# A causal attention layer whose middle block is dissolved into its score fills

## The diff under test

The block `middle` is gone. Its projections, the values and their transposes go one half at a time through bank 7, between fills of the score steps, and the output product and the transposes of the result take that bank at new fills. The weighted values, which were 17 rows used of each 32, are read out into a tile `weighed`, with the heads' rows interleaved with the sums, and a DMA packs two groups into the 128 rows of one part of `attnT`; the output product then sums over 2 parts and not over 4. It, the sums with the residual and the normalising by the spread reciprocals come in pairs. The value product of the second piece is issued in two parts, one per key tile, behind fills 9 and 10 of a step.

The core of the diff:

```diff
...
+    SHARED = 7
...
-        wo = sb("wo", [P, G, D])
+        wo = sb("wo", [P, G // 2, D])
...
-        v = sb("v", [P, QT, HEADS, 2 * HD])
+        v = sb("v", [P, QT, HEADS, HD, 2])
...
-        spread = sb("spread", [P, 2, T])
+        spread = sb("spread", [P, T])
+        vT = sb("vT", [P, T])
...
+        weighed = sb("weighed", [P, 2, T])
+        attnT = sb("attnT", [P, G // 2, T])
...
-        def over_batches(eng, before, step, middle, after):
+        def over_batches(eng, before, step, after):
             def batch(b, last, more):
-                for g in range(2):
-                    step((b, g), (b - 1, g + 2) if last else None, last)
-                middle(b, last, more)
-                for g in range(2, 4):
-                    step((b, g), (b, g - 2), last)
+                for p in range(G):
+                    weighed = ((b - 1, p + 2) if last else None) if p < 2 else (b, p - 2)
+                    step(b, p, (b, p), weighed, last, more)
 
             before()
             batch(0, False, True)
             with eng.Fori(1, B - 1) as b:
                 batch(b, True, True)
             batch(B - 1, True, False)
-            for g in range(2, 4):
-                step(None, (B - 1, g), True)
+            for p in range(2):
+                step(B, p, None, (B - 1, p + 2), True, False)
...
-            def move_sums(b, g):
+            def pack(b, g):
 
                 hold(sp, s.av_copied, group(b, g) + 1, s.held)
-                if not (isinstance(b, int) and group(b, g) == 0):
+                first = isinstance(b, int) and group(b, g) == 0
+                if not first:
                     hold(sp, s.recip_ready, group(b, g), s.held)
-                sp.dma_start(moved[:], attnT[HD:P:2 * HD, g, :]).then_inc(s.sums_moved, 16)
+                sp.dma_start(moved[:], weighed[1:P:2 * HD, g % 2, :]).then_inc(s.sums_moved, 16)
+                if g == 0 and not first:
+                    hold(sp, s.y_ready, 2 * b, s.held)
+                row = 64 * (g % 2)
+                sp.dma_start(attnT[row:row + 64, g // 2, :], weighed[0:P:2, g % 2, :]).then_inc(packed[g % 2], 16)
...
+            def step(b, p, scored, weighed, last, more):
+                done = ((b, p - 3) if p == 3 else (b - 1, p + 1) if last else None)
+                if done:
+                    pack(*done)
+                if p:
+                    if scored:
+                        row_of_peaks(b, p - 1)
+                elif last:
+                    row_of_peaks(b - 1, 3)
+                if more and p == 1:
                     store_part(b + 1, 0)
-                if last:
-                    store_recip(b - 1, G - 1)
-                if more:
+                if done:
+                    store_recip(*done)
+                if more and p == 1:
                     store_part(b + 1, 1)
-                if last:
-                    spread_recip(b - 1, G - 1)
-                if more:
+                if done:
+                    spread_recip(*done)
+                if more and p == 2:
                     store_part(b + 1, 2)
                     store_part(b + 1, 3)
+                if p == 3 and last:
+                    keep_result(b - 1)
+                if weighed and scored:
+                    tb, tg = weighed
+                    if p < 2 or more:
+                        load_stack(tb + 1, tg)
...
+            def weigh(b, g, n, kts=None):
 
                 if n == 0:
                     wait(pe, s.av_copied, group(b, g))
+                if g % 2 == 0 and n == 0:
+                    pe.wait_ge(s.v_copied, 2 * b + g // 2 + 1)
                 pe.wait_ge(s.masked, fill(b, g, HG * (n + 1)))
-                for kt in ATT[n]:
+                for kt in kts or ATT[n]:
                     col = ATT_COL[kt]
                     for i in range(HG):
                         row = 2 * HD * i
-                        last = nc.tensor.matmul(ps[row:row + 2 * HD, 6, P * kt:T], v[:, kt, HG * g + i, :],
+                        last = nc.tensor.matmul(ps[row:row + 2 * HD, 6, P * kt:T],
+                                                v[:, kt, HG * g + i, :, :].rearrange("p d a -> p (d a)"),
...
+                if kts != (1,):
+                    last.then_inc(s.av_ready, 1)
+
+            def project(b, q, half, bank):
+                for n, (a, x) in enumerate((a, x) for c in range(DC) for a, x in split_products(
+                        wh[:, q, c, P * half:P * half + P], wl[:, q, c, P * half:P * half + P],
+                        keep.xTh[:, c, ds(b * T, T)], keep.xTl[:, c, ds(b * T, T)])):
+                    last = nc.tensor.matmul(ps[:, bank, :], a, x, start=n == 0, stop=n == 3 * DC - 1)
                 last.then_inc(s.proj_ready, 1)
 
...
-
...
+            def values(b, half):
+                for n, (a, x) in enumerate((a, x) for c in range(DC) for a, x in split_products(
+                        wh[:, 2, c, P * half:P * half + P], wl[:, 2, c, P * half:P * half + P],
+                        keep.xTh[:, c, ds(b * T, T)], keep.xTl[:, c, ds(b * T, T)])):
+                    last = nc.tensor.matmul(ps[:, SHARED, :], a, x, start=n == 0, stop=n == 3 * DC - 1)
+                last.then_inc(s.v_ready, 1)
+
...
+
+            def outputs(b, pair):
+                pe.wait_ge(s.attn_ready, 2 * (b + 1))
+                for t in range(2):
+                    at = P * (2 * pair + t)
+                    for c in range(G // 2):
+                        last = nc.tensor.matmul(ps[:, SHARED, D * t:D * t + D], attnT[:, c, at:at + P], wo[:, c, :],
+                                                start=c == 0, stop=c == G // 2 - 1)
...
+            def shared_bank(b, p, f, scored, last, more):
+                if p == 0:
+                    if f == 2 and last:
+                        peak_rows(b - 1, 3)
+                    if f == 4 and more:
+                        wait(pe, s.peaks_copied, group(b, 0))
+                        project(b + 1, 0, 0, SHARED)
+                    if f == 7 and more:
+                        pe.wait_ge(s.proj_read, 4 * b + 5)
+                        project(b + 1, 0, 1, SHARED)
+                    if f == 10 and scored:
+                        if more:
+                            pe.wait_ge(s.proj_read, 4 * b + 6)
+                        else:
+                            pe.wait_ge(s.peaks_copied, group(b, 0))
+                        values(b, 0)
+                elif p == 1:
+                    if f == 0 and scored:
+                        values_T(b, 0)
+                    if f == 2 and scored:
+                        pe.wait_ge(s.v_copied, 2 * b + 1)
+                        peak_rows(b, 0)
+                    if f == 4 and more:
+                        pe.wait_ge(s.peaks_copied, group(b, 1))
+                        project(b + 1, 1, 0, SHARED)
+                    if f == 7 and more:
+                        pe.wait_ge(s.proj_read, 4 * b + 7)
+                        project(b + 1, 1, 1, SHARED)
+                elif p == 2:
+                    if f == 2:
+                        if more:
+                            pe.wait_ge(s.proj_read, 4 * b + 8)
+                        peak_rows(b, 1)
+                    if f == 4:
+                        pe.wait_ge(s.peaks_copied, group(b, 2))
+                        values(b, 1)
+                    if f == 6:
+                        values_T(b, 1)
+                    if f == 10 and last:
+                        pe.wait_ge(s.v_copied, 2 * b + 2)
+                        outputs(b - 1, 0)
+                else:
+                    if f == 0 and last:
+                        pe.wait_ge(s.z_ready, QT * b - 2)
+                        outputs(b - 1, 1)
+                    if f == 2:
+                        if last:
+                            pe.wait_ge(s.z_ready, QT * b)
+                        else:
+                            pe.wait_ge(s.v_copied, 2 * b + 2)
+                        peak_rows(b, 2)
+                    if f == 6 and last:
+                        pe.wait_ge(s.peaks_copied, group(b, 3))
+                        transposed(b - 1, 0)
+                    if f == 8 and last:
+                        pe.wait_ge(s.xT_lo, 2 * b - 1)
+                        transposed(b - 1, 1)
...
+                        if f == 1:
+                            if tg:
+                                weigh(tb, tg - 1, 2)
+                            elif last:
+                                weigh(b - 1, G - 1, 2)
+                        if f == 5:
+                            weigh(tb, tg, 0)
+                        if f in (9, 10):
+                            weigh(tb, tg, 1, ((1,), (3,))[f - 9])
+                    shared_bank(b, p, f, scored, last, more)
...
+            def copy_weighed(b, g):
                 act.wait_ge(s.av_ready, 3 * group(b, g) + 3)
-                if g == 0:
-                    wait(act, s.y_ready, QT * b)
```

(216 more changed lines are left out.)

174 lines of the change are left out of this document (46 added, 128 removed).

## The program it belongs to

```python
def _L1_attn_ref(x, Wq, Wk, Wv, Wo):
    B, S, _ = x.shape
    q = (x @ Wq.T).reshape(B, S, N_HEADS, HEAD_DIM).transpose(0, 2, 1, 3)
    k = (x @ Wk.T).reshape(B, S, N_HEADS, HEAD_DIM).transpose(0, 2, 1, 3)
    v = (x @ Wv.T).reshape(B, S, N_HEADS, HEAD_DIM).transpose(0, 2, 1, 3)
    q = _apply_rope(q)
    k = _apply_rope(k)
    scores = jnp.einsum('bhqd,bhkd->bhqk', q, k) / np.sqrt(HEAD_DIM).astype(np.float32)
    causal = jnp.tril(jnp.ones((S, S), dtype=bool))
    scores = jnp.where(causal, scores, -jnp.inf)
    attn = jax.nn.softmax(scores, axis=-1)
    out = jnp.einsum('bhqk,bhkd->bhqd', attn, v)
    out = out.transpose(0, 2, 1, 3).reshape(B, S, N_HEADS * HEAD_DIM)
    return out @ Wo.T
# ...
x = _layernorm(x + _L1_attn_ref(x, L1_attn_Wq, L1_attn_Wk, L1_attn_Wv, L1_attn_Wo), axis=-1)
```

## The kernel as it stood

| | us |
|---|---|
| time before, median of 3 runs | 3056.91 (3054.29 to 3067.53) |
| the profiled execution, its own time | 3058.32 |
| its span | 3056.4 |
| TensorE matmuls busy | 2584.0 (85%) |
| TensorE weight loads busy | 1934.3 (63%) |
| VectorE busy | 1668.8 (55%) |
| ScalarE busy | 1221.5 (40%) |
| GpSimd busy | 635.9 (21%) |
| mean granted TensorE clock | 0.882 |

### Its profile

The page is one execution under the profiler, slowest core; times in us unless marked ns, Lnnn a source line. Parts: engine busy times, 40 slices in busy tenths (PEclk is TensorE's granted clock), DMA queues, the critical chain, the costliest instruction groups (busy, mean ns, idle before and its releaser), DMA issues. The chain is left out here.

```text
span 3056.4 us, 43097 instructions
## 1 busy us (share of the span) xinstructions
PE 2584.0 (85%) x11984; PEld 1934.3 (63%) x11984; DVE 1668.8 (55%) x3798; ACT 1221.5 (40%) x2402; POOL 635.9 (21%) x784
## 2 busy tenths in 40 slices
PE   7788773799999975877777773899999999999997
PEld 5556552687877763444434442688778878887886
DVE  5777763466676765555555644344454445445444
ACT  3443431454555542443344441343433333343343
POOL 1112110000000001222222220233333323333332
PEclk8789886899999986567767776899999999999999
DMA  2000002654544435333333310433343334343342
GB/s 106 7 14 7 7 0 30 136 144 115 141 121 125 130 91 147 99 91 92 87 94 102 98 44 19 117 115 109 104 122 108 113 98 122 113 114 99 114 115 74
DMA packets 115762, 281.52 MB, mean 92 GB/s; under 512 B 22619, under 2 KB 23643, under 8 KB 114779
## 3 DMA queue, kind: packets, MB, share of 16 engines
q1 hardware_dynamic: 115661, 280.40, 33.9%
HBM read 241.77 MB, written 34.11 MB: 90 GB/s over the span
## 5 line engine op out<-in xcount | busy, mean ns | idle before, releaser
L1246 POOL TENSOR_TENSOR moe1e_scaled<-moe1e_silu,moe1e_share 128x512 f32<-128x512 f32 x256 | 332.4, 1298 | 715.8 <-ACT moe1e_silu L1107 715.8
L1154 DVE TENSOR_TENSOR moe1e_act<-ps,moe1e_scaled 128x512 f32<-128x512 f32 x264 | 182.5, 691 | 492.6 <-POOL moe1e_scaled L1246 492.6
L1009 PE MATMUL ps<-xT_high,moe1e_guh 128*128 128x512 f32 (+1 forms) x1056 | 413.2, 391 | 17.4 <-DVE moe1e_gul L1141 16.2
L1009 PE MATMUL ps<-xT_high,moe1e_gul 128*128 128x512 f32 (+1 forms) x1056 | 411.9, 390 | 0.0
L1009 PE MATMUL ps<-xT_low,moe1e_guh 128*128 128x512 f32 (+1 forms) x1056 | 411.8, 390 | 0.0
L1123 ACT CAST moe1e_acth<-moe1e_act 128x512 fp32r<-128x512 f32 x264 | 164.8, 624 | 478.0 <-DVE moe1e_act L1154 478.0
L1745 DVE CUSTOM_DVE_ANT_0 ps<-ps,c_causal 128x384 f32<-128x384 f32 (+3 forms) x512 | 239.6, 516 | 211.0 <-PE ps L1475 173.7
L1475 PE MATMUL ps<-c_k_stack,c_q_stack 48*128 48x384 f32 (+3 forms) x512 | 195.0, 481 | 120.2 <-DVE c_row_max L1745 47.6
L1642 ACT ACTIVATE c_probs<-ps 128x512 f32<-128x512 f32 (+1 forms) x384 | 187.5, 527 | 245.5 <-PE ps L1497 241.5
L1475 PEld LDWEIGHTS ps<-c_k_stack,c_q_stack 48*128 48x128 f32 x512 | 114.1, 261 | 239.8 <-issue 125.3
L1009 PEld LDWEIGHTS ps<-xT_high,moe1e_guh 128*128 128x128 f32 x1056 | 198.9, 188 | 62.9 <-issue 18.9
(11 more groups left out here) (252 smaller groups left out, 5157.4 us busy)
## 6 DMA issues: line engine op xcount, KB each, us to landing
moe1e_share<-share SPq DMA_DIRECT2D x256, 256.0 KB, 3.7
moe1e_raw<-in_units SPq DMA_DIRECT2D x128, 384.0 KB, 3.0
moe0e_share<-share SPq DMA_DIRECT2D x92, 512.0 KB
moe0e_raw<-in_units SPq DMA_DIRECT2D x92, 256.0 KB, 3.7
parts<-c_high SPq DMA_DIRECT2D x64, 256.0 KB, 3.0
c_q_stack<-parts SPq DMA_DIRECT2D x64, 192.0 KB, 3.8
c_k_stack<-parts SPq DMA_DIRECT2D x64, 192.0 KB, 4.8
parts<-c_low SPq DMA_DIRECT2D x32, 256.0 KB, 3.1
```

The lines of the kernel that those rows point to most:

```text
L1009: last = nc.tensor.matmul(ps[:, 2 * h + part, :], a, x[:, c, ds(blk * BLOCK + h * T, T)], start=c == 0 and n == 0, stop=c == DC - 1 and n ...
L1154: nc.vector.tensor_tensor(act_all[:, k, h, :], ps[:, 2 * h + 1, :], scaled[:, h, :], ALU.mult)\
L1246: nc.gpsimd.tensor_tensor(scaled[:, h, :], silu[:, h, :], shares[:, T * h:T * h + T], ALU.mult)\
```

## Forecast, written ahead of the run

TensorE was taken to set the pace in the second attention layer, much of its busy time at a low clock. Savings of 5.9 + 2 + 4.5 + 4 - 5 = 11.4 us per batch, times 7, gave 2977 us, range 2925 to 3050.

## Timing with the edit

New time over old: 0.976, so faster.

The changed kernel takes 2983.8 us (median of 4 runs, 2981.14 to 2993.65) against 3056.82: ratio 0.976, interval 0.9728 to 0.9793, so 73 us faster. Its profiled execution was the slowest of the four, 2993.65 us, with a span of 2991.7.

A forecast was written before the change was run, and what follows sets the result against it.

The forecast's parts named there:

- The 6.91 us of VectorE stay: Second attention layer, once per batch: VectorE's standstill of 6.91 us was forecast to remain, so nothing was booked for it.
- The 5.9 us value wait goes, and is gained in full: Middle block: TensorE's 5.94 us wait for the copied values disappears, booked as 5.9 us saved per batch.
- The waits of 1.91 and 1.23 us around the output product, 2 saved: TensorE's two waits around the output product go with the middle block, 2 us counted as saved per batch.
- The output product is halved, 4.5 us: Packing heads into 64 rows halves the output product's matmuls, about 4.5 us less per batch.
- The clock rises earlier, 4 us: Projections spread through the first two steps raise TensorE's granted clock earlier, estimated at 4 us per batch.
- New handshakes on the one shared bank, and the spread reciprocals, 5 us: Cost per batch: bank handshakes behind score fills, and reciprocals needed at fill 9 behind a peaks round trip, about 5 us.
- The other side: Without the long dense block TensorE's clock never rises; batches stretch by 15 to 20 us, about 3110 us; slower: chance 0.11.

## Afterwards

### Why the prediction was right, and which steps of it were not

The prediction was 2977 us (2925 to 3050), 80 us faster; 2984 and 73 came. A turn of the loop over batches fell by 10.5 us in the traces, with 11.4 forecast. The total is right, but three steps were wrong and two mis-sized, and that they nearly cancelled is luck.

**Main cause.** TensorE has less to do, and VectorE stalls less on the fetching of its instructions. About 48 of the 73 us are the change of the work: with the fetching taken away on both sides, by 64 memsets of one column ahead of VectorE's loop, the kernel before takes 3029 us and the changed one 2979. The largest piece there is the output product, halved by packing two groups of heads into 128 rows: its busy time fell by 4.1 us a turn, and issuing each output product twice took 28 us back by the medians and 33 by the ratios. The rest of the 48 us, 15 to 20, is not split up by any run. The other 26 us or so were not aimed at: VectorE in the kernel before stood still for 6.1 to 7.7 us at each of five returns to the loop's start. The memsets alone ended that and took 33 us off it; they took some 7 off the changed kernel, less than the noise of the two ratios.

**"The 6.91 us of VectorE stay": wrong.** The forecast read the gap, labelled "issue", as a fixed cost of the loop. It depended on where the loop's code lay and on what the other engines could do meanwhile: in the changed kernel VectorE stood still for 3 us, and TensorE waited 0.8 us there and not 6.6. TensorE's wait for maxima fell by 5.6 us a turn.

**"The 5.9 us value wait goes, and is gained in full": wrong as a gain.** This is TensorE's wait for the copied values behind the middle block. It went with that block, but it hid another wait. With the value copies put ahead of ScalarE's wait for stores in the kernel before, 4.1 us came back as TensorE waiting for exponentials, and the time fell by 9 us, where full gain of the 4 us a turn taken off that wait would be 28. With two roundings moved into later fills instead (and the memsets in place), the output product waited 6.1 us for the normalised values and not 1.9, and the gain was 6 us, within noise. The round trip of the reciprocals through DRAM lay right behind. It still does: the changed kernel's output product waits 4.3 us a turn for it.

**"The waits of 1.91 and 1.23 us around the output product, 2 saved": wrong sign.** In the changed kernel they are 4.3 and 0.9 us, 2.1 more a turn.

**"The output product is halved, 4.5 us": right, slightly large.** It took 3.0 us less a turn with the fetching in place (9.75 to 6.72), where the first of its two lots and at times the second ran at the low clock, and 4.1 less without it.

**"The clock rises earlier, 4 us": the mechanism is visible, the size isn't its own.** Behind the first projection, early in a turn, the value product takes 1.07 us and not 1.93. But of the rise of the granted clock from 0.72 to 0.78, the memsets alone gave 0.72 to 0.77 in the kernel before: its clock had been low after VectorE's gap at the return, with the projections where they always were. With the memsets the change adds 0.77 to 0.79. Against it stands what no term had: outside the dense block the projections and values took 2.0 us more a turn for the same matmuls.

**"New handshakes on the one shared bank, and the spread reciprocals, 5 us": too small.** TensorE's waits for the bank are 7.6 us a turn: transposes of the result 2.9, projections and values behind the copied maxima 2.2 and behind VectorE's products 1.2, the value transposes 0.8, the maxima 0.5. The spread reciprocals are the 2.4 us by which the wait for the normalised values grew; if they are booked here and not under the step on the output product's waits, this term is 10.0. What paid for it was in no term: the 5.6 us a turn of the wait for maxima, and 1.7 of the value products' wait for GpSimd.

**The other side, a clock that never rises without the dense middle block, did not come.** In one turn of the changed kernel TensorE was back at the high level (2.4 GHz) by 1389 us, right behind the first projection, in the next one by 1464 us, behind the value product after it.

**The split value product** had no term in the forecast and needs none: issued whole it took 2976.9 us, and split 2979.3, both with the memsets, with ratios whose intervals overlap.

What stays open: why the changed kernel, which fetched as many packets a turn, lost so little by it. The traces show where the gap at the return is shorter. In the kernel before, the packet that runs within it starts 3.1 to 5.0 us after VectorE stops, in the changed kernel 0.6 to 0.9 us after; from the packet's end VectorE needs 1.5 to 1.9 us in both. With 768 KB of loads issued a step later in the kernel before, the packet started 3.0 to 4.0 us after the stop, which points to data in flight as a part of it; what the rest is no run shows. In the changed kernel's profiled execution, the slowest of its four, two turns took 71.4 and 72.4 us, as with the memsets (71.5), and the other three 75, with the output product's second lot at the low clock (3.6 to 3.8 us and not 2.0). Whether fetching is behind those three was not tried.

### What to carry to other kernels

Before a wait is booked as a gain, ask what ends next behind it: two experiments each cut a 5.9 us wait to 2.0, and kept 1 us a turn or less. Work taken off the busy engine (here half the matmuls of a product, by filling all 128 rows) was paid nearly one for one: putting it back cost 3.8 us a turn for 4.3 us of matmuls. And where an engine has a gap marked "issue" at the return of a loop, shift its code by some instructions before anything else is compared: that alone was worth 33 us here, and it can make small edits look good or bad for a reason that isn't theirs: a value product issued whole and not in two parts was 9 us slower by the medians, and with the memsets 2 us faster, neither clear of noise.

### What the runs showed of the hardware

Sixty-four instructions more on VectorE made the kernel 33 us faster. Before, each turn fetched five packets of 8 KB, one of which ended at 1492.6 us, 1.9 us before VectorE went on after standing still for 6.91 us; with the memsets the loop of the same length fetched none. The Trainium skill, "Runtime: NRT & Kernel Launch", section "Instruction fetch mechanics", says that a taken branch whose target isn't in the window of two pages that the engine holds forces a DMA fetch before it can go on; the traces agree in that the packets and the gap come at the loop's return, and the memsets show that where the code lies decides whether they come. The same section has the refills in blocks of 16 KiB; the packets of the queue that went silent (q14) were 8 KB, while another instruction queue (q8) moved packets of 16 KB.

Also unexpected: the gap fell only from a mean of 6.9 to one of 5.5 us when 768 KB of loads were issued a step later. And the gap cost TensorE more than idle time: of the 5.0 us a turn that the memsets saved, 2.9 were TensorE's idle time and 2.1 its busy time, as the granted clock, low behind each gap, rose from 0.72 to 0.77.
